# Shared expert of a two-layer MoE kernel: the high fp16 part of each gelu result is made by ScalarE, the low part by VectorE

**Trace summary.** The page is one execution under the profiler, slowest core; times in us unless marked ns, Lnnn a source line. Parts: engine busy times, 40 slices in busy tenths (PEclk is TensorE's granted clock), DMA queues, the critical chain, the costliest instruction groups (busy, mean ns, idle before and its releaser), DMA issues.

```text
span 777.3 us, 17109 instructions
## 1 busy us (share of the span) xinstructions
PE 535.0 (69%) x5073; PEld 407.8 (52%) x5074; DVE 564.1 (73%) x1215; ACT 411.8 (53%) x752; POOL 380.9 (49%) x369
## 2 busy tenths in 40 slices
PE   1476635635558947999996367764599699999940
PEld 0132235533335535878885256653266468788830
DVE  4988577877768825888885378875788367888835
ACT  1299899816324315665662367844435166566610
POOL 4032102150678771666666112246787527878760
PEclk9999958885569977999998599967699989999985
DMA  9400000000111622544441410000113134444318
GB/s 290 108 0 0 1 0 1 0 0 1 38 47 45 142 62 53 89 89 87 90 95 50 162 54 2 2 21 32 52 43 100 45 58 89 90 92 89 80 51 317
DMA packets 90829, 51.83 MB, mean 67 GB/s; under 512 B 71482, under 2 KB 79892, under 8 KB 90772
## 3 DMA queue, kind: packets, MB, share of 16 engines
q1 hardware_dynamic: 81556, 32.07, 17.4%
q0 software_dynamic: 9216, 19.02, 8.1%
HBM read 16.28 MB, written 24.30 MB: 52 GB/s over the span
## 4 chain that ended last, share of the span: by engine, by line
PE 36%; DVE 18%; POOL 17%; issue 11%; ACT 9%; DMA 5%; SPq 2%; POOLq 0%; DVEq 0%; ACTq 0%
POOL routed_rows L620 15%; PE PC L1181 7%; PE PC L1183 4%; PE PC L1182 4%; PE PA L1165 3%; PE PA L1167 3%; PE PA L1166 3%; PE PC L967 2%; DVE BN L1201 2%; DMA RR<-expert_results 2%; PE PB L1165 1%; PE PB L1166 1%; PE PB L1167 1%; PE PA L947 1%; ACT SC L701 1%
## 5 line engine op out<-in xcount | busy, mean ns | idle before, releaser
L656 POOL DMA_INDIRECT expert_results<-RR,DG x160 | 173.7, 1086 | 102.3 <-DVE RR L1768 62.0
L620 POOL DMA_INDIRECT routed_rows<-big,SLQ x128 | 147.6, 1153 | 69.7 <-issue 37.1
L903 ACT ACTIVATE SC<-PA,B1T,scl 128x256 f32<-128x256 f32 x216 | 104.4, 564 | 96.4 <-PE PA L1167 96.1
L1181 PE MATMUL PC<-W2H,big 128*128 x640 | 121.7, 222 | 6.0 <-issue 4.3
L1182 PE MATMUL PC<-W2H,big 128*128 x640 | 119.9, 219 | 0.0
L1183 PE MATMUL PC<-W2L,big 128*128 x640 | 119.6, 219 | 0.0
L1759 DVE SCALAR_TENSOR_TENSOR big<-SC,scl,big 128x1024 f16<-128x1024 f32 x80 | 102.7, 1284 | 2.8
L788 ACT ACTIVATE SC<-PA,B1T,scl 128x512 f32<-128x512 f32 x64 | 44.8, 776 | 67.1 <-PE PA L1090 63.6
L1165 PE MATMUL PA<-big,W1H 128*128 128x256 f16 x216 | 61.3, 284 | 24.9 <-DMA big<-routed_rows 23.1
L1181 PEld LDWEIGHTS PC<-W2H,big 128*128 128x128 f16 x640 | 62.1, 97 | 28.3 <-issue 18.1
L1756 DVE TENSOR_SCALAR big<-SC,scl 128x1024 f16<-128x1024 f32 x80 | 60.4, 755 | 12.0 <-ACT SC L903 11.0
(11 more groups left out here) (262 smaller groups left out, 1331.7 us busy)
## 6 DMA issues: line engine op xcount, KB each, us to landing
RR<-expert_results SPq DMA_DIRECT2D x16, 512.0 KB, 4.3
routed_rows<-big SPq DMA_DIRECT2D x24, 130.0 KB
expert_results<-RR,DG POOLq DMA_INDIRECT x160
X<-n_L_attn_a_hidden_states SPq DMA_DIRECT2D x2, 1024.0 KB, 6.7
big<-in_L_ffn_w SPq DMA_DIRECT2D x1, 2048.0 KB, 8.7
routed_rows<-big,SLQ POOLq DMA_INDIRECT x128, 2.4
out_x<-X SPq DMA_DIRECT2D x8, 256.0 KB, 4.8
big<-routed_rows SPq DMA_TRANSPOSE x80
```

The lines of the kernel that those rows point to most:

```text
L620: pool.indirect_dma_start(routed, bass.IndirectOffsetOnAxis(ap=SLQ[:, slot, t, c:c + 1], axis=0), XHL[:, slot, t, c, :].bitcast(I32), None ...
L656: pool.indirect_dma_start(results, bass.IndirectOffsetOnAxis(ap=DG[:, k, r, 0:1], axis=0), YT[:, k, r, :], None).then_inc(result_stored[k] ...
L903: ins = act.activation(HF[:, k % 3, b * RU:(b + 1) * RU], up_out(k, b), ACT.Gelu, scale=INV1, bias=B1T[:, bass.ds(b1_at + b, 1)])
L1181: pe.matmul(o, hh, W2H[:, at], start=(b == 0), stop=False)
```

**Timings so far.**

- time, three runs: 779.16 us median (778.27 to 783.1)
- profiled execution: 779.03 us, span 777.3 us
- PE, DVE, ACT, POOL busy: 535.0, 564.1, 411.8, 380.9 us
- share of the chain of work that ended last: PE 36%, DVE 18%, POOL 17%, issue 11%, ACT 9%
- POOL `routed_rows` (L620), share of that chain: 15%
- idle of PE before L1144 (`shared_down`), released by DVE L1661: 17.6 us
- high part on DVE (L1659), 32 times: median 746 ns
- low part on DVE (L1661), 32 times: median 1284 ns
- layer 0: last shared addition starts; first routed gelu starts: 280.83 us; 298.28 us
- layer 1: last shared addition starts; first routed gelu starts: 614.22 us; 622.83 us

**Task.**

```python
def _L0_ffn_ref(x, gate_w, gate_b, w1, b1, w2, b2, ws1, bs1, ws2, bs2):
    ...
    for e in range(E):
        h = jax.nn.gelu(xf @ w1[e] + b1[e], approximate=False)
        out = out + combine[:, e:e + 1] * (h @ w2[e] + b2[e])
    shared = jax.nn.gelu(xf @ ws1 + bs1, approximate=False) @ ws2 + bs2
    return (out + shared).reshape(orig_shape)
```

**Modification.** The multiplication that makes the high part leaves VectorE's `shared_split` and becomes an activation (Identity with the same scale) on ScalarE, in a new part `shared_high` with lag 1: in ScalarE's order the high part of step n stands behind the gelu of step n+1. VectorE waits for it and makes the low part as before.

```diff
-                steps(act, NA, 4, [(0, shared_gelu), (1, turn_gates)])
+                def shared_high(n, h, k):
+                    slot = k // 2
+                    act.wait_ge(a_read[k % 2], read("A", f"shared{layer}", k % 2, 2 * h + k // 2))
+                    wait(act, s["y_ready"], layer * NG + 2 * h + k // 2 - 1)
+                    b = slice(2 * (k % 2), 2 * (k % 2) + 2)
+                    act.activation(HH[:, slot, b, :], HF[:, k, :].rearrange("p (b t) -> p b t", b=2),
+                                   ACT.Identity, scale=SH).then_inc(s["hh_ready"], 1)
+
+                steps(act, NA, 4, [(0, shared_gelu), (1, shared_high), (1, turn_gates)])
...
-                    dve.tensor_scalar(HH[:, slot, b, :], hf, SH, None, ALU.mult).then_inc(s["hh_ready"], 1)
                     dve.wait_ge(s["hh_ready"], m + 1)
                     dve.scalar_tensor_tensor(HL[:, slot, b, :], hf, SH, HH[:, slot, b, :], ALU.mult,
                                              ALU.subtract).then_inc(s["hl_ready"], 1)
```

**Estimate beforehand.** TensorE has no idle in the middle of the shared stage, and POOL's scatters set when routed experts can begin. 779 + 4 (layer 1 stalls beyond slack) + 5 (lower clock) = 788 us, range 780 to 796.

**Effect.** The edit cost 0.83% of the run time.

The changed kernel takes 786.7 us (median of 10 runs, 784.72 to 788.19), the kernel before 779.84 us (median of 10): ratio 1.0083, 95% interval 1.0066 to 1.01. It is slower, by 0.8%, inside the range and close to the 788 us of the forecast. The profiled execution took 787.73 us, with a span of 786.0 us; the spans of the two profiled executions thus differ by 8.7 us, the medians by 6.9 us.

A forecast was written before the change was run, and what follows sets the result against it.

The forecast's parts named there:

- The new dependence, 2.5 us of idle per group: Shared stage: low part of step n-2 waits for ACT's high part behind step n-1's gelu; TensorE stalls about 2.5 us per group.
- The lower clock as a second term: Behind new stalls the granted clock drops, about 1.7 us lost each; layer 0 +1, layer 1 8 us, something over half expected.
- The slack of layer 1: Layer 1, TensorE through near 614 to second routed unit at 624.36: about 9 us free, so 4 of 13 us remain.
- In layer 0 nothing is left over: Layer 0: stage ends about 11 us later, but some 15 us before the first routed work swallow it all.
- DVE loses 0.75 us which no steady step waits for; at best a fraction of a microsecond comes back: Shared stage: DVE sheds 0.75 us per step; only a fraction of a microsecond returns, where DVE lays out rows for POOL.
- The path to the other side: ACT's instructions overlap more, clock stays up, both layers' slack holds all, and DVE's earlier rows bring 778 us.

**Why the prediction was right, and which steps of it missed.**

The main cause of the slowdown is ScalarE's order. The high part of a step was put behind the gelu of the next step; that gelu waits for TensorE's up products of the next step, and TensorE, which then has only one more step's up products and a small transpose ahead of the down products, had to wait for gelu, high part and low part in a row. With the high part moved directly behind its own gelu, and nothing else changed, the kernel took 767.52 us instead of 786.7 us. The order thus costs 19.2 us, more than the whole measured slowdown of 6.9 us; the remainder of the change is a gain of 12.4 us.

- **The new dependence, 2.5 us of idle per group: right.** It was forecast from one gelu start plus three durations; these add up to 580.4, and the forecast wrote 580.6. The trace after shows 2.34 to 2.44 us of idle in 12 of its 14 stalls, with ScalarE's high part at 1.14 us (about 1.1 was taken), and 3.96 us from the gelu's start to the down products (1.45 us in the group of the kernel before that the forecast used). With TensorE's idle filled by 11 unused matmuls the distance between groups was 9.28 us (584.83 to 594.11), against 6.78 us before: 2.5 us. The forecast let the stage of layer 1 end 13 us later by this alone; with the idle filled its last shared addition came 13.0 us later.
- **The lower clock as a second term: right in kind, too small in size.** The forecast took 1.7 us per stall from one 10 us window at clock 0.83 and counted somewhat over half of 8 us in layer 1. Nearly every stall lowered the clock: with the idle filled and the clock at 1.00 the kernel took 8.9 us less (777.77 us), and of five distances between groups of layer 1 four shrank by 1.4 us and one by 2.7 us. So most stalls cost 1.4 us, not 1.7, but all of these cost something. The last shared addition of layer 1 came 9.6 us later by the clock (94.1 against 84.5 us after the last attention copy), where the forecast counted about 5 us.
- **The slack of layer 1: right in kind, somewhat too small in size.** The forecast let about 9 us of a growth of up to 21 us be swallowed. The growth was 22.6 us (last shared addition 94.1 us after the stage's last attention copy, against 71.5 us), and 10.7 us of it stayed, so 11.9 us were swallowed: the first routed gelu came only 15.6 us later, and another 4.9 us returned behind it. TensorE now came to the routed experts with their first rows loaded and with its clock up. Before, the clock granted to it was 0.58 from 620 to 630 us, the time of layer 1's first routed up products; after, it was 1.00 from 630 to 640 us. The up products of layer 1's first two routed units waited 5.68 and 1.76 us before the change for rows being loaded; after, they waited for nothing. How the 4.9 us divide between the rows and the clock was not measured. The lines before:

```profile
619.86 0.39 PE L1165 MATMUL PA<-big,W1H 128*128 128x256 f16 x1 [5.68 <-DMA big<-routed_rows]
...
624.36 0.39 PE L1165 MATMUL PA<-big,W1H 128*128 128x256 f16 x1 [1.76 <-DMA big<-routed_rows]
```

```profile
620.00:630.00 10.00, 8.14 (x44) 5.40 (x43) 3.00 (x5) 4.56 (x10) 0.00 (x0) 0.58 0.30 56
```

and the first one after:

```profile
634.68 0.28 PE L1173 MATMUL PA<-big,W1H 128*128 128x256 f16 x1
```

- **"In layer 0 nothing is left over": right beside the kernel before, wrong as a statement on the stall.** Layer 0 became 1.3 us shorter from first scatter to first routed gelu (101.3 to 100.0 us). But with the lag kept in layer 0 and taken out of layer 1 the kernel took 771.08 us, 3.6 us more than without any lag. The slack of some 15 us held against the old end of the scatters, and the same change moved that end forward: the last scatter of layer 0 starts 87.5 us after the first, not 92.5 us.
- **"DVE loses 0.75 us which no steady step waits for; at best a fraction of a microsecond comes back": this step failed.** No step of the shared expert waited for it, but GpSimd did. A scatter that began while VectorE's multiplication or low part ran was held until that was through: in the kernel before 42 of 44 such scatters ended 0.83 or 0.84 us after it. With the multiplication gone from VectorE, and ScalarE's order put right, the scatters took 137.4 us instead of 147.6 us in all, and the kernel 767.52 us instead of 779.93. With the multiplication done by VectorE in addition, the scatters took 143.4 us and the kernel 775.0 us, with GpSimd's idle before them unchanged at 69.7 us; 4.9 us of the gain of 12.4 us are not accounted for by this. The scatters were on the chain that ended last (15% of the span), so this was worth more than VectorE's own time would tell. The waits don't name it: a scatter that is held counts as busy, and no semaphore stands behind the hold.

That the forecast of 788 us came so near is in part luck. Its layer 1 came out as 10.7 us instead of 9 us, from a clock term and a slack that were both larger than forecast. It had left out a gain of 12.4 us, and this did no harm only because the order's cost hid it: in the changed kernel TensorE ended last in both layers, so shorter scatters could not show in layer 1, and in layer 0 they were used up by the stalls but for 1.3 us.

The path to the other side that it named (the clock stays up, the slack of both layers holds all, 778 us) has the number of the kernel with the idle filled, 777.77 us, but not its reason. There the first routed gelu of layer 1 still came 6.0 us later than before (86.1 against 80.1 us after the last attention copy), and the time behind it was 4.3 us shorter; layer 0 was 5.8 us shorter up to its first routed gelu (95.5 against 101.3 us).

The Trainium skill, "SBUF — State Buffer", section "SBUF: two separate sides", describes a pair of ports that VectorE and GpSimd share, as an exclusive lock which the one that starts first holds for its whole instruction while the other blocks. For scatters that begin second the ends agree: they follow the end of VectorE's instruction by the same 0.83 us, and do not stretch in proportion to the overlap. In the other direction this case shows no such block, and there the measurement decides: in the kernel before, 62 multiplications and low parts began while a scatter ran, and all took their usual 0.74 to 0.75 us or 1.28 to 1.29 us. The same page says that this holds for VectorE operations in a two-port mode, and for those with two SBUF inputs against a GpSimd operation that reads SBUF. That would cover both the multiplication and the low part; the trace shows that both hold a scatter back, and by what rule it does not show.

**What to carry to other kernels.**

When a small operation moves to another engine, the place in that engine's program order matters more than its length: follow what the instruction ahead of it waits for, and see whether that leads back to the engine which waits for the result. Here one position in ScalarE's list was worth 19.2 us, the move itself a gain of 12.4 us. And before calling an engine's work free, look at neighbours that issue transfers: lengths that vary from one scatter to the next (here 0.96 to 1.73 us) can hold a wait, though they are listed as busy.

**What the runs showed of the hardware.**

- Behind TensorE's idles of 2.34 to 2.72 us the granted clock fell to 1.2 GHz in all seven groups of layer 1, in a stage in which matmuls otherwise filled it; in layer 0 it stayed at 1.00 behind one idle of 2.34 us (265.21 us). In one group of layer 1 the down products took 0.29 to 0.31 us each from 582.01 us on and 0.22 us from 585.45 us on; in the next group they stayed at about 0.31 us to their end. Filling the idle with unused matmuls made the kernel 8.9 us faster.
- GpSimd's indirect scatters take 0.95 to 0.96 us where VectorE is idle. One that begins under a VectorE multiplication or low part ends 0.83 us after that instruction does, up to 1.73 us in all before the change and 1.95 us with the order put right. Two that began 0.07 us after a multiplication's start were not held.
- ScalarE's Identity with a scale, 1024 float32 to fp16 columns in SBUF, took 1146 ns, VectorE's multiplication of the same data 746 ns. The slower engine was the better place for it, once the order was right: 767.52 us against 779.93 us.
